# A long convolution with K split in fp32r instead of three bf16 terms

**Profiler page.** How to read it: one execution, slowest core, us unless ns; L and a number is a source line. 1 busy time by engine, 2 the same in 40 slices (tenths; PEclk the granted TensorE clock), 3 DMA queues, 4 the chain that set the end, 5 groups by cost and what they waited for, 6 DMA issues and landing times.

```text
span 308.6 us, 4667 instructions; the slowest of 8 cores (300.8 to 308.6 us)
## 1 busy us (share of the span) xinstructions
PE 265.2 (86%) x1942; PEld 222.6 (72%) x1942; DVE 168.5 (55%) x293; ACT 121.2 (39%) x186; POOL 71.4 (23%) x74
## 2 busy tenths in 40 slices
PE   0057659189799999799999999999999999999995
PEld 0056548168798888588878888888886888888884
DVE  3697654306893656965476666656647434333021
ACT  0831121302660446754364555556345333232001
POOL 0778850000064054800440170030000000020000
PEclk9997976759999999989999999999999999999999
DMA  7848699490298267955794796575584445442004
GB/s 196 284 122 182 144 200 286 111 305 27 72 338 269 88 172 255 278 155 200 208 336 165 202 290 219 198 246 183 188 259 151 136 136 173 168 136 68 2 0 136
DMA packets 20885, 56.20 MB, mean 182 GB/s; under 512 B 4384, under 2 KB 6688, under 8 KB 20608
## 3 DMA queue, kind: packets, MB, share of 16 engines
q1 hardware_dynamic: 13824, 39.75, 40.7%
q0 software_dynamic: 3648, 11.67, 12.8%
q10 hardware_dynamic: 3392, 4.49, 5.8%
HBM read 54.74 MB, written 1.16 MB: 181 GB/s over the span
## 4 chain that ended last, share of the span: by engine, by line
PE 69%; DMA 12%; DVE 5%; issue 2%; ACTq 2%; ACT 1%; POOL 1%; DVEq 0%; POOLq 0%
PE banks L541 67%; DMA k_pad<-kb 6%; DMA tt<-k_pad 2%; DMA adraw<-ad,aoff 2%; DMA raw<-wg 2%; PE banks L661 2%; ACTq L783 2%; POOL adraw L468 1%; DVE lo L1065 1%; PE banks L668 1%; DVE adsplit L1065 1%; ACT adsplit L765 0%; DVE prod L1115 0%; ACT hi L765 0%; DVE k L1015 0%
## 5 line engine op out<-in xcount | busy, mean ns | idle before, releaser
L1065 DVE TENSOR_TENSOR lo<-raw,hi 128x1024 fp32r<-128x1024 f32 (+1 forms) x82 | 93.9, 1158 | 69.5 <-ACT hi L765 69.4
L765 ACT ACTIVATE hi<-raw 128x1024 fp32r<-128x1024 f32 (+1 forms) x82 | 81.3, 1005 | 89.9 <-DMA raw<-wg 38.2
L541 PE MATMUL banks<-hi,xhi 128*128 128x512 f32 (+1 forms) x176 | 69.5, 395 | 2.0 <-ACT xhi L765 2.0
L541 PE MATMUL banks<-lo,xhi 128*128 128x512 f32 (+1 forms) x176 | 68.5, 389 | 0.0
L541 PE MATMUL banks<-hi,xlo 128*128 128x512 f32 (+1 forms) x176 | 47.4, 387 | 0.0
L541 PE MATMUL banks<-xb,tt 64*128 64x96 bf16 (+16 forms) x768 | 32.4, 252 | 12.7 <-DMA tt<-k_pad 12.7
L468 POOL DMA_INDIRECT raw<-bg,boff x10 | 17.6, 1762 | 101.8 <-PE banks L541 101.2
L541 PEld LDWEIGHTS banks<-xb,tt 64*128 64x128 bf16 x768 | 28.1, 108 | 17.2 <-DMA tt<-k_pad 10.6
L541 PEld LDWEIGHTS banks<-hi,xhi 128*128 128x128 f32 x176 | 33.4, 190 | 8.1 <-ACT xhi L765 2.1
L541 PEld LDWEIGHTS banks<-hi,xlo 128*128 128x128 f32 x176 | 33.4, 190 | 6.6
L541 PEld LDWEIGHTS banks<-lo,xhi 128*128 128x128 f32 x176 | 33.5, 191 | 5.9
(11 more groups left out here) (147 smaller groups left out, 277.5 us busy)
## 6 DMA issues: line engine op xcount, KB each, us to landing
raw<-wg SPq DMA_DIRECT2D x40, 512.0 KB, 4.5
raw<-wd SPq DMA_DIRECT2D x22, 512.0 KB, 3.9
tt<-k_pad ACTq DMA_DIRECT2D x8, 408.0 KB, 10.7
tt<-k_pad SPq DMA_DIRECT2D x8, 408.0 KB, 10.2
raw<-wg SPq DMA_DIRECT2D x8, 192.0 KB, 6.9
xr<-xr ACTq DMA_DIRECT2D x1, 1024.0 KB, 6.5
xt<-xt SPq DMA_DIRECT2D x1, 1024.0 KB, 9.1
out<-silu SPq DMA_DIRECT2D x4, 128.0 KB, 1.9
```

What stands on the lines that cost most here:

```text
L541: return nc.tensor.matmul(out, w, x, start=start, stop=stop, skip_group_check=True)
L765: return nc.scalar.activation(out, in_, ACT.Copy)
L1065: return V.tensor_tensor(out, a, b, ALU.subtract)
```

**Starting point.**

| What | Before |
|---|---|
| Three runs, median (lowest to highest) | 309.05 us (308.04 to 309.37) |
| Profiled execution: its own time, its span | 310.44 us, 308.6 us |
| TensorE busy | 265.2 us (86%) |
| VectorE, ScalarE, GpSimd busy | 168.5, 121.2, 71.4 us |
| Convolution: matmuls of tt and xb | 768 |
| Such matmuls in 76 to 78 us, granted clock | 78, 1.00 |
| Such matmuls in 64 to 66 us, granted clock | 26, 0.50 |
| One of five VectorE steps that split a group of K out of PSUM (32 x 128) | 0.28 to 0.31 us |
| First matmuls after the convolution | at 80.11 us |
| One Toeplitz transfer | 408 KB, 10.2 to 10.7 us from issue to landing |

**Reference program.**

```python
K = 2.0 * einsum('hn,hnl->hl', Cs, exp(P)).real          # 64 heads, length 1024, built from log_dt, A, C
u_m = u * mask                                            # (32, 64, 1024)
y = irfft(rfft(u_m, 2 * L) * rfft(K, 2 * L))[..., :L]     # causal convolution of each head with its K
x = x + (y + u_m * D) * mask
gate = x @ W_gate.T + lora; up = x @ W_up.T + lora        # width 2752
x = x + (silu(gate) * up) @ W_down.T + lora
```

**Patch.** K is stored to HBM once, as fp32, and reloaded as fp32, one transfer for each head: the even head's on SyncE's queue, the odd head's on ScalarE's. The tile is then split on the chip into two fp32r terms, hi by ScalarE (`tt_hi`) and lo by VectorE (`tt_lo`). x has two fp32r terms as well, so the convolution has two products with tiles for each pair of shifts and halves, not three. The skip factor D is added from a table while K is moved out of PSUM. The sines' arguments are folded by an absolute value instead of a second rounding, the coefficients are combined ahead of the sine, the exponentials of the later groups move behind the first sines, the weight transfers are placed between the tiles' transfers, and the gathers wait for the first store of K. The diff, cut to its core:

```diff
+LOADED_AFTER = {1: (2, 3), 3: (4, 5, 6), 4: (7,), 5: (8,), 6: (9,)}
...
-TERMS = 3
+
 HALF = P // 2
 PAIRS = CH // 2
 NTT = 6
-WARM_UP = [60, 24]
+WARM_UP = [18, 12]
 SPLIT_PAIRS = [slice(0, 3), slice(3, 5), slice(5, 7), slice(7, 8)]
-K_LAST_AT = 2
+K_LAST_AT = 1
+K_STORED_BEFORE = 8
 X_PARTS = [slice(0, 2), slice(2, PAIRS)]
 TW = L + HALF
...
-    k_d = nc.dram_tensor("k_pad", [CH, TERMS, KPAD], BF16, kind="Internal")
+    k_d = nc.dram_tensor("k_pad", [CH, KPAD], F32, kind="Internal")
...
-        tt = [early.take(f"tt{i}", [TERMS, TW], BF16) for i in range(NTT)]
-        xb = early.take("xb", [TERMS, PAIRS, 2, C, CB], BF16)
+        tt, ttraw = [], []
+
+        def toeplitz_home(region):
+            at = region.skip(2 * TW * 4)
+            tt.append(place(f"tt{len(tt)}", at, [2, TW], F32R))
+            ttraw.append(place(f"ttraw{len(ttraw)}", at + TW * 4, [TW]))
+
+        for i in range(NTT - 2):
+            toeplitz_home(early)
+        at = early.skip(2 * PAIRS * 2 * C * CB * 4)
+        xs = place("xs", at, [2, PAIRS, 2, C, CB], F32R)
+        xr = place("xr", at + PAIRS * 2 * C * CB * 4, [PAIRS, 2, C, CB])
...
-            return bass.AP(tensor=k_d, offset=h * TERMS * KPAD + 1, ap=[[1, HALF], [KPAD, TERMS], [1, TW]])
+            return bass.AP(tensor=k_d, offset=h * KPAD + 1, ap=[[1, HALF], [1, TW]])
...
-            return (k_ap[GROUPS[g], :, P:KPAD].rearrange("h t (a b) -> a (h t) b", b=NA),
-                    groups[g]["kb"][0:NA].rearrange("p h t b -> p (h t) b"))
+            return k_ap[GROUPS[g], P:KPAD].rearrange("h (a b) -> a h b", b=NA), groups[g]["ksb"][0:NA]
...
-            sp.dma_start(k_ap[:, :, 0:P], zero[0:CH, :, :]).then_inc(s_zst, 16)
-            sp.dma_start(xt[:, :, :, :, :], xt_d).then_inc(s_xt, 16)
-            sp.dma_start(ident[:, :], id_d).then_inc(s_id, 16)
+            sp.dma_start(k_ap[:, 0:P], zero[0:CH, :]).then_inc(s_zst, 16)
+            sp.dma_start(xr[:, :, :, :, :], xr_d).then_inc(s_xr, 16)
...
-            for i in range(EARLY_SLOTS):
+
+            def toeplitz(pair):
+                if pair >= NTT:
+                    sp.wait_ge(s_conv, 2 * (pair - NTT + 1))
+                for h in (2 * pair,):
+                    sp.dma_start(ttraw[pair % NTT][half_rows(h), :], toeplitz_source(h)).then_inc(s_tt[pair % NTT], 16)
+
+            sp.dma_start(xt[:, :, :, :, :], xt_d).then_inc(s_xt, 16)
+            for i in range(2):
                 load(i)
-
-
             sp.wait_ge(s_zst, 16)
             for g in range(NG):
-                if g == EARLY:
-
-                    sp.wait_ge(s_xrest, 2 * (TERMS - 1))
-                    sp.wait_ge(s_kst[EARLY - 1], 16)
-                    for i in range(EARLY_SLOTS, SLOTS):
+                sp.wait_ge(s_kst[g], 16)
+                for pair in range(GROUPS[g].start // 2, GROUPS[g].stop // 2):
+                    toeplitz(pair)
+                    for i in LOADED_AFTER.get(pair, ()):
                         load(i)
-                sp.wait_ge(s_kst[g], 16)
-                for h in heads_of(g):
-                    if h % 2 == 0:
-                        if h // 2 >= NTT:
-                            sp.wait_ge(s_conv, 2 * (h // 2 - NTT + 1))
-                        sp.dma_start(tt[h // 2 % NTT][half_rows(h), :, :], toeplitz_source(h)).then_inc(s_tt[h // 2 % NTT], 16)
+            sp.dma_start(ident[:, :], id_d).then_inc(s_id, 16)
...
+            pool.wait_ge(s_kst[0], 16)
...
-                x = xb[half, 0:TERMS - i, h // 2, q, 0:C - d, :].rearrange("p t c b -> p t (c b)")
-                return mm(conv_bank(h)[:, 0:TERMS - i, d * CB:], w, x, (d, q, i) == (0, 0, 0), (d, q, i) == (C - 1, 1, TERMS - 1))
+                x = xs[half, 0:2 - i, h // 2, q, 0:C - d, :].rearrange("p t c b -> p t (c b)")
+                return mm(conv_bank(h)[:, 0:2 - i, d * CB:], w, x, (d, q, i) == (0, 0, 0), (d, q, i) == (C - 1, 1, 1))
...
-                        for i in range(TERMS):
...
+                        for i in range(2):
...
+            def load_odd(pair):
+                if pair >= NTT:
+                    act.wait_ge(s_conv, 2 * (pair - NTT + 1))
+                act.dma_start(ttraw[pair % NTT][half_rows(1), :], toeplitz_source(2 * pair + 1)).then_inc(s_tt[pair % NTT], 16)
+
+            def tt_hi(pair):
+                act.wait_ge(s_tt[pair % NTT], 32 * (pair // NTT + 1))
+                copy(tt[pair % NTT][:, 0, :], ttraw[pair % NTT][:, :]).then_inc(s_tthi, 1)
...
-            for h in range(CH):
+            for h in heads_of(0):
                 magnitudes(h)
             act.wait_ge(s_small, 1)
-            nc.scalar.activation(s["trig"], s["ang"], ACT.Sin, scale=SIN_SCALE).then_inc(s_smallA, 1)
+            nc.scalar.activation(s["trig"][:, 0:CH], s["v"], ACT.Sin, scale=SIN_SCALE)
+            nc.scalar.activation(s["trig"][:, CH:2 * CH], s["va"], ACT.Sin, bias=cst[:, CQUARTER:CQUARTER + 1],
+                                 scale=-SIN_SCALE).then_inc(s_smallA, 1)
             sines(0)
             act.wait_ge(s_xr, 16)
-            copy(xb[:, 0], xr[:, :, :, :, :]).then_inc(s_xb, 1)
-
+            xs_hi(0)
+            for h in range(GROUPS[1].start, K_STORED_BEFORE):
+                magnitudes(h)
             store_k(0)
-            act.wait_ge(s_zst, 16)
-            act.wait_ge(s_kst[0], 16)
-            for h in heads_of(0):
-                if h % 2:
-                    load_odd(h)
-            act.wait_ge(s_xrest, 1)
-            copy(xb[:, 1, X_PARTS[0]], xr[:, X_PARTS[0]]).then_inc(s_xb, 1)
+            for h in range(K_STORED_BEFORE, CH):
+                magnitudes(h)
+                if h == CH - 3:
+                    act.wait_ge(s_zst, 16)
+                    act.wait_ge(s_kst[0], 16)
+                    for pair in range(2):
+                        load_odd(pair)
             sines(1)
+            xs_hi(1)
             store_k(1)
-            act.wait_ge(s_xrest, 3)
-            copy(xb[:, 1, X_PARTS[1]], xr[:, X_PARTS[1]]).then_inc(s_xb, 1)
+            sines(EARLY)
             act.wait_ge(s_kst[1], 16)
-            for h in heads_of(1):
-                if h % 2:
-                    load_odd(h)
-            sines(EARLY)
+            for pair in range(2, 4):
+                load_odd(pair)
+            tt_hi(0)
...
+            piece_hi(0)
+            tt_hi(1)
+            piece_hi(1)
+            store_k(EARLY)
+            tt_hi(2)
+            act.wait_ge(s_kst[EARLY], 16)
+            for pair in range(4, 6):
+                load_odd(pair)
+            piece_hi(2)
+            tt_hi(3)
+            piece_hi(3)
+            x_hi(0)
+            load_odd(6)
+            tt_hi(4)
+            for i in range(4, 6):
                 piece_hi(i)
-            store_k(EARLY)
-            for i in range(2, 5):
-                piece_hi(i)
-            act.wait_ge(s_kst[EARLY], 16)
-            for h in heads_of(EARLY):
-                if h % 2:
-                    if h // 2 >= NTT:
-                        act.wait_ge(s_conv, 2 * (h // 2 - NTT + 1))
-                    load_odd(h)
-            x_hi(0)
+            tt_hi(5)
+            load_odd(7)
+            piece_hi(6)
+            x_hi(1)
+            tt_hi(6)
+            piece_hi(7)
+            tt_hi(7)
+            x_hi(2)
...
-                t, heads = groups[g], GROUPS[g]
                 dve.wait_ge(s_kmm, g + 1)
-                k = k_bank(g).rearrange("p (h b) -> p h b", b=NA)
-                first = k[0:1, :, 0:1].rearrange("p h b -> p (h b)")
-                after(step(V.scalar_tensor_tensor(first, first, 1.0, par[0:1, 5, heads], ALU.add, ALU.add)))
-                after(step(V.tensor_copy(t["kb"][0:NA, :, 0], k)))
-                after(step(V.tensor_tensor(t["ksb"][0:NA], k, t["kb"][0:NA, :, 0], ALU.subtract)))
-                after(step(V.tensor_copy(t["kb"][0:NA, :, 1], t["ksb"][0:NA])))
-                V.tensor_tensor(t["kb"][0:NA, :, 2], t["ksb"][0:NA], t["kb"][0:NA, :, 1], ALU.subtract).then_inc(s_ksb, 1)
-
+                V.tensor_tensor(groups[g]["ksb"][0:NA], k_bank(g).rearrange("p (h b) -> p h b", b=NA), skip[0:NA, GROUPS[g]],
+                                ALU.add).then_inc(s_ksb, 1)
...
+            def tt_lo(pair):
+                dve.wait_ge(s_tthi, pair + 1)
+                home = tt[pair % NTT]
+                sub(home[:, 1, :], ttraw[pair % NTT][:, :], home[:, 0, :].bitcast(F32)).then_inc(s_ttlo, 1)
...
+            tt_lo(0)
             tables(EARLY)
             piece_lo(0)
+            tt_lo(1)
             k_out(EARLY)
             dve.wait_ge(s_mask, C)
             dve.wait_ge(s_xt, 16)
-            for i in range(3):
-                evacuate(i)
             piece_lo(1)
+            evacuate(0)
+            tt_lo(2)
+            piece_lo(2)
+            evacuate(1)
+            tt_lo(3)
+            piece_lo(3)
+            evacuate(2)
+            tt_lo(4)
+            x_lo(0)
             evacuate(3)
-            x_lo(0)
-            piece_lo(2)
+            piece_lo(4)
+            tt_lo(5)
```

(176 more changed lines are left out.)

19 lines of the change are left out of this document (9 added, 10 removed).

**Estimate beforehand.** Up to 80 us the kernel prepares, then TensorE is busy to the end. Four pairs of 3.7 us end at 65, the main stage starts at 67.5: 80 - 67.5 = 12.5 saved, 309 - 12.5 = 296.5 us, range 286 to 313.

**After the run.** Change in run time: +6.1%.

| What | Before | After |
|---|---|---|
| Median of 10 runs each | 309.87 us | 328.36 us |
| Ratio after to before, 95% interval | | 1.061, 1.058 to 1.064 |
| Span of the profiled execution | 308.6 us | 324.3 us |
| Convolution's products, PE busy | 768, 32.4 us | 512, 56.4 us |
| First matmul of the main stage | 80.11 us | 94.61 us |

The account below looks back on a forecast made before the run.

Parts of the forecast that it names:

- an fp32r product of the convolution at 57 ns: Convolution on TensorE: 115 ns where weight loads bind, taken as 57 ns with two 64-row halves side by side, 3.7 us a pair.
- the sum: Start of the main stage moves from 80 to 67.5 us, saving 12.5 us, which makes 296.5 us of 309.
- a low clock in the gaps: TensorE between pairs of the convolution: a low clock would eat part of the gain; no size given.
- The main stage was forecast to begin at 67.5 us: Four pairs of products end at 65 us, evacuation and the x split at 67.5, against 80 before.
- The 43 ns of the prediction: Convolution of the kernel before: 352 remaining bf16 products take 15.21 us, 43 ns each.
- loads that don't overlap, 323 us: Convolution: fp32r weight loads of two halves don't overlap, 7.4 us a pair, main stage at 95, 323 us; slower had 0.17.
- The first split: Ahead of the convolution: the first tile pair's split expected at about 33.5 us, behind the second K group.
- The splits on ScalarE and VectorE: Every tile pair is split, about 1.07 and 1.23 us, 18 us over both engines in all.
- not 278: Reload of K as tiles: 278 KB instead of 408 KB a head.
- The last K store: Ahead of the last tiles: issued at about 39 us, done at 43, its tiles landed by 47 and split by 50.

**Why the prediction was wrong.**

It forecast 296.5 us (286 to 313); measured were 328.36 us, 6.1% above the kernel before.

**The step that failed: an fp32r product of the convolution at 57 ns.** That is its pace at the high clock, and the sum took the high clock for granted, with "a low clock in the gaps" as a correction that was given no number. Measured were 107 ns (404 products in 43.29 us) at granted clock 0.50, which all eight cores showed without a change from 40 to 90 us. Eight pairs took 59.7 us (33.23 to 92.92), where 512 products at 57 ns make 29 us. The main stage was forecast to begin at 67.5 us and began at 94.61, 27 us late; 50 ns more on each of 512 products are 25.6 us. Main cause of the measured outcome: the convolution became a stream of fp32r weight loads with few columns behind each (108 on average), which doesn't raise TensorE's clock from 1.2 GHz. Three runs show it. With the same 512 products, as few columns behind each, read as bf16 and all else kept, the clock rose to 0.98 or 1.00 on seven of eight cores within 10 us of the first product, and the kernel took 306.74 us (0.987 of the kernel before). With the fp32r products widened to 256 columns each, more work, the clock rose to 1.00 on every core, a product took 62 ns, and the main stage began at 70.4 to 83.3 us instead of 90.0 to 95.4. Six cores then had spans of 296.0 to 311.5 us; the other two, at a granted clock of 0.81 from 80 to 230 us, set the total of 320.15 us, still below 328.36. And with the fp32r products as narrow as they were, but 12 products of 512 columns put ahead of each of the last six pairs to hold the clock near 1.00, a product took 57.5 ns: the pace follows the clock.

**Why the kernel before escaped it.** Its last 384 bf16 products took 15.16 us, 39 ns each; they pulled the clock from 0.50 to 1.00 while they ran (26 in 64 to 66 us, 78 in 76 to 78 us). The 43 ns of the prediction divide by the 352 products that the chain of waits counts. A third fewer products at 107 ns make the slower convolution.

The Trainium skill, "TensorE: Matmul & The Clock Gate", Part 1, says that the default state is throttled and that activity releases it, with two levels in its table. The traces agree on the levels, 0.50 and 1.00 at either end of each change in the convolution. They differ on the release: 43.29 us of fp32r products without a wait left the clock at 0.50, so here the measurement decides, and being busy was not enough. The same page says, under "Weight-path perf modes — Fast Weight Load (FWL) and DoubleRow", that the fast weight load is for operands that are not fp32. The traces agree for fp32r: a 64x128 load took 188 ns (median on a core with the products widened, most of them at clock 1.00), against 95 ns, the median for bf16 in the kernel before.

**The rival in the prediction, loads that don't overlap, 323 us, came near the time but not by its mechanism.** It put the main stage at 95 us; measured were 94.61 and 328.36 us, and the nearness is luck. Two 64-row halves do work side by side: with extra wide products holding the clock at 1.00, a pair of 64 products took 3.68 us, 57.5 ns each, half the 115 ns of 128-row products in the kernel before. The low clock brought the price back to 107 ns, so its 7.4 us a pair was nearly met by 6.8. The Trainium skill, "TensorEngine Tiling (Array Packing)", Key Properties, says that different tiles can load weights and multiply in parallel; these 57.5 ns against 115 agree.

**The cold start was not it.** With 40 more warm-up products and no gap before the first pair, the clock was at 1.00 for three pairs on three cores; on one of them a wait of 2.2 us came then, and the next 320 products ran at 107 ns. Those three began the main stage some 7 us earlier than without, the slowest cores did not, and the kernel took 332.4 us. A single lift of the clock, by 24 added products of 512 columns ahead of the third pair, sped up two pairs and a little of the third after them, and the kernel took 337.17 us. Twelve such products ahead of each of the last six pairs took back what they gave: 330.13 us at best.

**What held.** The first split was forecast for 33.5 us and ended at 33.09. The splits on ScalarE and VectorE, at 1.09 and 1.29 us a pair, delayed nothing that TensorE needed once it was this slow. The main stage behind it took 229.7 us against 228.5: its first 116 products took 25.32 us against 22.55, since it began at the low clock, and the rest made up for some of that. A tile transfer is 272 KB in the unit in which the kernel before has 408 KB, not 278; nothing hangs on it.

**A second, smaller miss.** The last K store was forecast for 39 us and was issued at 45.25 on the slowest core. Its product stands behind the first pair on TensorE, which took 6.9 us instead of 3.7. The product ended at 41.2; then 3.6 us passed before VectorE began to move K out of PSUM, and the profile names no engine for them. On cores 4 to 7 that move began at once, and the store was issued at 40.9 to 42.4 us. It didn't set the end: TensorE had work from 49.6 to 92.9 us without a wait. With the products read as bf16 TensorE did wait for tiles, 16.0 us on the slowest core, where the same unexplained wait of VectorE lasted 11.42 us: with cheap products too the rest of the change gave 1.3%, some 4 us, where the sum had 12.5.

What stays open: what makes TensorE issue only in bits, and VectorE start late, on cores 0 to 3 some time between 37 and 50 us. The profile names nothing that they wait for, and no run was made for it. It isn't the change: in the kernel before, TensorE issues in bits on the same four cores between 38 and 47 us.

**What to carry to other kernels.**

Fewer products are not less time when each has a slower weight load: count the loads at both clocks, and read the clock where the loads will run. A stream bound by fp32r weight loads, with few columns behind each, can sit at the low clock for tens of microseconds while the profile shows TensorE 100% busy, as it did here from 49.6 to 92.9 us. Before changing the operand's kind, look for a way to give each load more columns: at clock 1.00, 2.4 times the columns made a product 8% longer (62 against 57.5 ns). Dummy products to lift the clock must be paid for from what they give back; here 12 of them ahead of a pair cost 2.95 us and gave some 3 us.

**What was unexpected of the hardware.**

- TensorE busy for 43 us without a wait didn't get the high clock. The same weights with 256 columns behind each got it within some 6 us (0.84 in the window of 38 to 40 us, after a start at 32.5).
- The same narrow stream kept the clock when it was lifted first, for 11 us (34.74 to 46.46 us, less 0.69 us of K products), lost it around waits of 2.2 and 0.92 us, and on four of eight cores once right behind a pair with no wait. With 256 columns it kept it through waits of 0.67 and 0.46 us, and where it had lost it in the gaps of 40 to 48 us, it got it back by itself by 56 us.
- The same narrow loads in bf16 lifted the clock from 0.50 within some 6 us of their start (32.87 us on one core, 1.00 in the window of 38 to 40 us).
- With the products widened, two neighbouring cores stood at 0.81 from 80 to 230 us of the main stage, while the other six were at 0.99 or 1.00. No run here shows why.
